# A two-FFN-and-attention block on 8 cores: w1 stored as three arrays, one for each of its transfers

### What is the reference?

```python
def ffn(x, gate_w, gate_b, w1, b1, w2, b2):       # 8 experts, 128 x 128 each
    scores = xf @ gate_w + gate_b
    topk_s, topk_i = jax.lax.top_k(scores, 2)
    comb = jnp.zeros_like(scores).at[jnp.arange(n)[:, None], topk_i].add(topk_s)
    h = jnp.maximum(jnp.einsum('nd,edh->neh', xf, w1) + b1, 0.0)
    eo = jnp.einsum('neh,ehd->ned', h, w2) + b2
    return jnp.einsum('ne,ned->nd', comb, eo)

def attn(x, u, w, tmk, tmv, tmr, Wk, Wv, Wr, Wo, bo):
    x_sh = jnp.pad(x, ((0, 0), (1, 0), (0, 0)))[:, :-1, :]
    ...                                            # k, v, r: products of mixes of x and x_sh
    wkv = _wkv_scan(k, v, u, w)                    # a linear recurrence over the tokens
    return jnp.einsum('btd,ed->bte', wkv * r, Wo) + bo

x = x + 0.5 * ffn(layernorm(x), ...)
x = x + attn(layernorm(x), ...)
x = x + 0.5 * ffn(layernorm(x), ...)               # the same weights again
```

### Which lines change?

In memory, w1 was one array of 128 rows by 4 KB (8 experts by 128 floats), and each of the three transfers took a part of every row: 1 KB, 1 KB and 2 KB. Now it is three arrays, of 128 rows by 1 KB, 1 KB and 2 KB, each the whole source of one transfer. The tile in SBUF, the order of the issues, the semaphores and all other instructions are as they were. The kernel has two more inputs.

```diff
+W1_PARTS = ((0, 1), (1, 2), (2, 4))
...
-def macaron_kernel(nc, x, packed, w1, w2, b2, att_w, out):
+def macaron_kernel(nc, x, packed, w1_0, w1_1, w1_2, w2, b2, att_w, out):
...
-    E = w1.shape[1]
+    E = PAIRS * PAIR
+    w1 = (w1_0, w1_1, w1_2)
...
             load(sp, 0)
-            for lo, hi in ((0, 1), (1, 2), (2, 4)):
-                part = slice(lo * PAIR, hi * PAIR)
-                started = sp.dma_start(w1_f[:, part], w1[:, part])
-                started.then_inc(w1_in[lo], 16)
+            for (lo, hi), part in zip(W1_PARTS, w1):
+                sp.dma_start(w1_f[:, lo * PAIR:hi * PAIR], part).then_inc(w1_in[lo], 16)
             sp.dma_start(w2_f[:], w2).then_inc(w2_in, 16)
...
+    w1 = np.asarray(L0_ffn_w1)[::-1].transpose(1, 0, 2)
     repeated = {
         "packed": packed,
-        "w1": np.asarray(L0_ffn_w1)[::-1].transpose(1, 0, 2),
+        **{f"w1_{n}": w1[:, lo * PAIR:hi * PAIR] for n, (lo, hi) in enumerate(W1_PARTS)},
         "w2": np.asarray(L0_ffn_w2)[::-1].transpose(1, 0, 2),
```

More of the change, by code:

```diff
@@ L70, in parse @@
     return [(name, int(number)) for name, _, number in (word.partition(".") for word in text.split())]
-def macaron_kernel(nc, x, packed, w1, w2, b2, att_w, out):
+def macaron_kernel(nc, x, packed, w1_0, w1_1, w1_2, w2, b2, att_w, out):
     T, D = x.shape
-    E = w1.shape[1]
+    E = PAIRS * PAIR
+    w1 = (w1_0, w1_1, w1_2)
     UNITS = T // UNIT
     TT = T // P
-    assert D == P and w1.shape == (P, E, P) and T % UNIT == 0 and E == PAIRS * PAIR
+    assert D == P and T % UNIT == 0 and [part.shape for part in w1] == [(P, (hi - lo) * PAIR, P) for lo, hi in W1_PARTS]
     order = parse(ORDER)
```

### Where does the old version spend its time?

How to read it: one execution, slowest core, us unless ns; L and a number is a source line. 1 busy time by engine, 2 the same in 40 slices (tenths; PEclk the granted TensorE clock), 3 DMA queues, 4 the chain that set the end, 5 groups by cost and what they waited for, 6 DMA issues and landing times.

```text
span 92.8 us, 2097 instructions; the slowest of 8 cores (89.4 to 92.8 us)
## 1 busy us (share of the span) xinstructions
PE 82.8 (89%) x620; PEld 77.6 (84%) x620; DVE 74.4 (80%) x296; ACT 56.7 (61%) x159; POOL 38.0 (41%) x90
## 2 busy tenths in 40 slices
PE   3998399999999999999899988999999989999940
PEld 3997399999999898997778778798879979799740
DVE  0541594899589999999999999799999996955981
ACT  6021774685876799889839697587954591137300
POOL 6520056301770397059885268442830365010000
PEclk9999859999999999999999999999999999999999
DMA  1569600000000000000000000000000010001001
GB/s 40 125 105 326 232 19 0 0 11 0 0 0 4 0 7 0 4 0 0 4 0 0 7 0 0 0 0 0 28 28 7 0 35 28 0 7 57 0 0 57
DMA packets 3179, 2.62 MB, mean 28 GB/s; under 512 B 304, under 2 KB 2784, under 8 KB 3168
## 3 DMA queue, kind: packets, MB, share of 16 engines
q1 hardware_dynamic: 2688, 2.23, 8.0%
q10 hardware_dynamic: 480, 0.26, 1.5%
HBM read 1.96 MB, written 0.52 MB: 27 GB/s over the span
## 4 chain that ended last, share of the span: by engine, by line
DVE 38%; PE 21%; POOL 11%; issue 11%; DMA 9%; ACT 5%; SPq 1%; DVEq 1%; POOLq 0%
DVE OUT L704 11%; DVE X L704 9%; DMA w_f<-w 9%; PE O L888 5%; PE Z L861 3%; DVE XB L679 3%; DVE rcp L752 2%; PE Z L865 2%; PE Z L862 2%; POOL XA L447 2%; POOL fold L433 2%; POOL rstd L412 2%; DVE comb L668 2%; PE TR L825 2%; PE O L802 2%
## 5 line engine op out<-in xcount | busy, mean ns | idle before, releaser
L888 PE MATMUL O<-w_f,H 128*128 128x128 f32 x252 | 33.6, 278 | 0.5 <-DVE OUT L704 0.2
L536 ACT ACTIVATE H<-Z,pack 128x256 f32<-128x256 f32 x64 | 26.4, 476 | 11.2 <-PE Z L865 11.0
L888 PEld LDWEIGHTS O<-w_f,H 128*128 128x128 f32 x252 | 30.7, 191 | 1.8 <-DVE X L704 0.7
L861 PE MATMUL Z<-y_hi,w_hi 128*128 128x256 f32 x64 | 20.4, 318 | 2.0 <-DVE w_lo L578 1.8
L865 PE MATMUL Z<-y_lo,w_hi 128*128 128x256 f32 x64 | 18.7, 293 | 0.0
L862 PE MATMUL Z<-y_hi,w_lo 128*128 128x256 f32 x64 | 18.4, 288 | 0.0
L861 PEld LDWEIGHTS Z<-y_hi,w_hi 128*128 128x128 f32 x64 | 12.7, 198 | 2.8 <-issue 2.8
L704 DVE SCALAR_TENSOR_TENSOR OUT<-O,comb,OUT 128x128 f32<-128x128 f32 x42 | 12.6, 344 | 0.6
L865 PEld LDWEIGHTS Z<-y_lo,w_hi 128*128 128x128 f32 x64 | 12.6, 197 | 0.3 <-DVE y_lo L633 0.2
L862 PEld LDWEIGHTS Z<-y_hi,w_lo 128*128 128x128 f32 x64 | 12.7, 198 | 0.0
L802 PE MATMUL O<-ident 128*128 128x128 f32 x38 | 8.2, 383 | 3.1 <-POOL ident L396 1.6
(11 more groups left out here) (104 smaller groups left out, 145.8 us busy)
## 6 DMA issues: line engine op xcount, KB each, us to landing
w_f<-w SPq DMA_DIRECT2D x1, 512.0 KB, 9.2
out<-OUT SPq DMA_DIRECT2D x8, 64.0 KB, 1.5
X<-x SPq DMA_DIRECT2D x3, 128.0 KB, 7.8
w_f<-w SPq DMA_DIRECT2D x2, 128.0 KB, 5.8
w_f<-w SPq DMA_DIRECT2D x1, 256.0 KB, 8.4
att_T<-att_w SPq DMA_DIRECT2D x1, 256.0 KB, 7.6
X<-x ACTq DMA_DIRECT2D x1, 128.0 KB, 8.4
pack<-packed ACTq DMA_DIRECT2D x1, 78.5 KB, 2.3
```

The lines of the kernel that those rows point to most:

```text
L536: last = nc.scalar.activation(h_slot(j)[:, toks(k)], z_bank(j)[:, toks(k)], ACT.Relu, bias=b1_col[:, e:e + 1])
L861: nc.tensor.matmul(z, w1_hi[:, e], y_hi[f][:, toks(u)], start=True, stop=False)
L888: last = nc.tensor.matmul(out_bank(j, c)[:, at:at + P], h_slot(j)[:, at:at + P], w2_f[:, PAIR * p + k], start=True, stop=True)
```

### How fast was the old version?

| what | value |
|---|---|
| median of three runs | 92.59 us (92.42 to 92.88) |
| the profiled execution, slowest core | span 92.8 us |
| spans of the eight cores | 89.4 to 92.8 us |
| busy: TensorE, weight load, VectorE, ScalarE, GpSimd | 89%, 84%, 80%, 61%, 41% |
| read from memory, written | 1.96 MB, 0.52 MB |
| DMA packets | 3179, of these 304 under 512 B, 2784 under 2 KB |

### What did the forecast say?

The prediction took the arrival of w1 to bound the kernel where the change acts. w1 landing 0.5 to 1 us sooner, about half kept, gave minus 0.4 us and a forecast of 92.2 us, range 91.0 to 93.1.

### Faster or slower?

Change in run time: -0.58%.

The changed kernel took 92.19 us (median of 17 runs, 91.69 to 93.70); the kernel before took 92.88 us in 17 runs beside it. The ratio is 0.9942, with a 95% interval of 0.9914 to 0.9969: faster by 0.6%.

A forecast was written before the change was run, and what follows sets the result against it.

The forecast's parts named there:

- That the arrival of w1 bounds the start: At the start, the second w1 array's 7.99 us transfer was said to leave ScalarE idle 2.52 us and TensorE 1.84.
- The sum: Over the whole kernel: w1 0.5 to 1 us sooner, about half of it kept, minus 0.4 us.
- The slow clock as part of the price: Matmuls after TensorE's 1.84 us gap take 0.41 us, against 0.28 from 14.5 us on: the gap also costs clock.
- That adjacent rows are what helps: On w1's memory side, 1 KB pieces 4 KB apart become one adjacent block; the second array may land 0.5 to 1 us sooner.
- The dip in the DMA rate as a sign of the stride: Between 3 and 6.5 us, 26 to 128 GB/s against over 300 from 7.5 us; part of it can be the stride.
- The way to the other side: w2 or x passes w1 on the worst core, TensorE's gap grows 0.6, time 93.3 us; slower by over 0.5%: chance 0.22.

### Why was the prediction right, and where its reading was not?

**The time and its direction: right.** It forecast 92.2 us, in a range of 91.0 to 93.1, and faster as the likeliest outcome; 92.19 us was measured, with a ratio of 0.9942 (0.9914 to 0.9969). That the number came so close is luck in part: what it is added up from was not measured, and the profile that it read is of an execution longer than usual (its slowest core took 92.8 us, where the mean over 20 runs in the table below is 90.70).

**The main cause: the w1 transfers read 1 and 2 KB pieces at a pitch of 4 KB, and at that pitch they land later; on some core of the eight it is late enough to hold up TensorE.** With w1 left as one array in its place, and only its contents reordered so that each transfer reads one block, the kernel took 91.93 us, a ratio of 0.9941 (0.9919 to 0.9963): the whole gain. With three arrays that keep the 4 KB pitch it took 94.64 us, ratio 1.0227 (1.0181 to 1.0273); with adjacent blocks in three arrays of the same sizes, on another chip, 92.22 us, ratio 0.987 (0.9821 to 0.992).

**That the arrival of w1 bounds the start: right, but for some cores only.** The prediction took core 2 of the kernel before, where a w1 transfer of 7.99 us stood in the chain and TensorE had a gap of 1.84 us. In that profile ScalarE started rounding that transfer's data (the second pair, experts 2 and 3) at 8.77 us or later on three of eight cores; the other five did so at 7.00 to 7.41, and their gap was 0.2 us. After the change all eight started at 7.96 or sooner, with a gap of 0.2 us or less. The time is the slowest core's, and so the gain lies in the upper end of the spans. In the runs that the ratios are made of:

| kernel | runs | median span of a core | cores over 90.5 us | slowest core, mean |
|---|---|---|---|---|
| before | 20 | 90.00 | 14% | 90.70 |
| the changed kernel | 15 | 89.70 | 3% | 90.33 |
| one array, adjacent blocks | 12 | 89.70 | 0% | 90.13 |
| three arrays, 4 KB pitch | 6 | 90.30 | 44% | 92.72 |

All but the changed kernel's ran on one chip. Adjacent blocks in one array give a middling core 0.3 us, and the slowest one 0.57.

**The sum: right in its total, its terms not shown.** The prediction let w1 land 0.5 to 1 us sooner and kept half of it, 0.4 us. The mean start of the second pair's rounding over the eight cores went from 7.87 us to 7.08 (0.79 sooner, one profile each), but all of that comes from the three late cores, one of them 2.9 us sooner; in a program of the loads alone the pitch cost 0.14 to 0.21 us. The reordered array gave 0.57 us at the slowest core. No row gave the prediction the 0.5 to 1, and no run measures what share was kept.

**The slow clock as part of the price: right, in the executions that have a core so late.** On core 2 of the kernel before, behind the gap of 1.84 us, the granted clock was half (start and end us, length, busy time and count of TensorE, weight load, VectorE, ScalarE and GpSimd, granted clock, DMA share, GB/s):

```profile
10.00:11.00 1.00, 0.25 (x2) 0.28 (x3) 0.82 (x3) 1.00 (x4) 0.00 (x0) 0.95 0.73 264
11.00:12.00 1.00, 1.00 (x6) 1.00 (x6) 0.82 (x5) 0.48 (x2) 0.44 (x2) 0.50 0.16 55
```

That core ended at 92.8 us with a mean clock of 0.982, when core 0, with a gap of 1.02 us and no such stretch, ended at 90.8. Of these 2.0 us the longer gap is 0.8; the other 1.2, an estimate by subtraction, go with the slow clock. How often this happens differs: such cores, at a mean clock of 0.964 to 0.982 and a span of 92.1 to 94.4 us, stand out in 2 of 24 executions of the kernel before on one chip, in 9 of 18 on another, in 5 of 6 with three arrays at the 4 KB pitch, and in 2 of 57 of the five kernels without that pitch (none of the changed kernel's 17). The table of spans above counts the five with three arrays, but none of those of the kernel before, so its 0.57 us is plain waiting. It understates what such a late transfer costs where it is frequent: on the second chip the medians over all runs are 93.98 us before and 92.22 and 92.34 us without the pitch.

**That adjacent rows are what helps: the step that failed.** The prediction read it as scattered against adjacent. With rows 5 KB apart, as scattered as before, the kernel took 92.34 us beside 92.22 for adjacent blocks on the same chip, where the kernel before took 93.98 (the ratio of the runs compared is 0.9908, 0.9861 to 0.9954); with rows 64 KB apart the ratio was 0.996 (0.9929 to 0.9991). In a program of loads only, three such transfers took 2.53 us from adjacent blocks, 2.55 at a pitch of 5 KB, 2.67 at 4 KB, 2.76 at 8 KB and 2.61 at 64 KB (standard errors 0.02 to 0.03). What the change took away is the 4 KB pitch. The Trainium skill, in "DMA: Bandwidth & Descriptors", section "Latency and other measured facts", tells of row pitches at large powers of two (2 MiB and more) that are slow and that a few KiB of padding restored, and calls its explanation, that the streams fall on the same memory channels, an inference. The runs here agree as to padding, 1 KB of it being enough at 4 KB, and find the effect at pitches of 4 and 8 KB; they don't show the mechanism.

**The dip in the DMA rate as a sign of the stride: the dip itself isn't, its depth on that core is.** The prediction read the 26 to 128 GB/s of one core between 3 and 6.5 us as partly the stride's. A dip stays after the change (22 to 121 GB/s on core 2 between 3.5 and 5.5 us), and also with 5 KB rows (page of its slowest core, DMA over 0 to 20 us in 40 slices):

```profile
DMA  0001896723779989999841110000000001000000
GB/s 0 0 0 39 223 289 164 129 49 40 144 206 298 254 229 338 285 287 319 293 189 55 47 49 4 0 0 0 0 0 0 0 0 49 0 0 0 0 0 0
```

What differs is how evenly the cores are served. The mean of these rates over the seven slices from 3 to 6.5 us, for each of the eight cores of one execution:

| kernel | lowest core | highest core | mean of eight |
|---|---|---|---|
| before | 67 | 203 | 159 |
| three arrays, 4 KB pitch | 98 | 220 | 155 |
| the changed kernel | 143 | 181 | 161 |
| one array, adjacent blocks | 152 | 169 | 160 |
| three arrays of the same sizes, adjacent blocks | 129 | 174 | 147 |
| 5 KB pitch | 147 | 160 | 153 |
| 64 KB pitch | 133 | 160 | 147 |

The 67 GB/s is the core that the prediction read, and in that same execution core 6 moved 203. So at the 4 KB pitch the eight cores together move no less in this stretch, but some get far less of it than others, and the slowest core sets the time. This is one execution of each kernel, and not all on one chip; the share of cores over 90.5 us in the table of spans, 14% and 44% at the 4 KB pitch against 0% and 3%, fits it.

**The way to the other side** (w2 or x getting ahead of w1 on the worst core, for 93.3 us) did not come about in the median. The profiled execution of the changed kernel has something like it: core 4 waits for x until 4.1 us, where the others wait until 2.9 to 3.8, and ends at 91.6 us, in a run of 93.38 us; 2 of the 17 runs are that long. No run shows whether x got late by the change.

**What stays open.** Why three strided arrays have a core late enough for the slow clock in 5 of 6 runs, and one strided array on the same chip in 2 of 24 (94.64 against 92.53 us), when each transfer reads the same shape. Why the 4 KB pitch serves the cores unevenly. And why 0.14 to 0.2 us for three transfers alone becomes 0.3 us on a middling core and more on the slowest, when x, the constants and w2 are in flight beside them. No run separates these.

### What carries over to other kernels?

Look at the pitch in memory at which a transfer reads its pieces, not at its packet count alone: 4 and 8 KB were slow here, and for 4 KB either blocks stored as they are read or 1 KB of padding for each row put that right, at no instruction. On eight cores judge such a thing by the spans of all cores and over many runs: the middling core hid most of what the slowest one paid, and a single profile can be of an execution that is rare. And a load off the chain on most cores may still set the time on one.

### What did the runs show of the hardware?

- A 4 KB pitch doesn't show in the packets' durations: the median 1 KB packet takes 46 ns at every pitch and in adjacent blocks alike, and with 4 KB fewer packets take over 146 ns (20 of 384 in a set) than in adjacent blocks (26). The packets of a set keep each of the 16 DMA engines busy for 1.77 us at 4 KB and 1.86 in adjacent blocks, and yet the set takes 2.67 us against 2.53. The time lies between the packets.
- At a 4 KB pitch the cores are served unevenly: 67 to 203 GB/s by core between 3 and 6.5 us in one execution, where the changed kernel's cores get 143 to 181, with the same mean (159 and 161).
- Single packets are held for long in every kernel, whatever the layout: in the first microseconds the longest 1 KB packet of each profile takes 1.6 to 2.4 us, beside the usual 46 ns. The Trainium skill, in "DMA: Bandwidth & Descriptors", section "Latency and other measured facts", puts the memory's latency at 2 us under high load; these longest packets are of that size.
- The kernel before is not equally slow on two chips: 92.53 us (24 runs) on one and 93.98 us (18 runs) on the other, while kernels without the 4 KB pitch took 91.93 to 92.34 us on both. So the 4 KB pitch seems to cost more on one chip than on the other; there 9 of 18 runs have a core late enough for the slow clock, against 2 of 24. The reason was not looked for.
